# Score maxima spread over all slots with two transposes a unit, output projection over four units, its inverse root on VectorE, two batches per loop trip

### What is the reference?

```python
# x: (8, 1024, 512) float32; 16 heads of 32; FF = 2048
x = x + layernorm(attention(layernorm(x), Wqvk, Wo))
x = x + layernorm(ffn(layernorm(x), W1, b1, phases, w_real, w_imag, W2, b2))

def attention(h, Wqvk, Wo):
    q, v, k = split(h @ Wqvk)                     # (b, s, 16, 32) each
    scores = einsum('bshi,bthi->bsth', q, k)      # masked: t <= s only
    weights = softmax(scores / sqrt(512), axis=2)
    return einsum('bsth,bthi->bshi', weights, v).reshape(b, s, 512) @ Wo

def ffn(x, W1, b1, th, wr, wi, W2, b2):
    hidden = x @ W1 + b1
    q = hidden + (cos(th) * wr + sin(th) * wi) * wi * sin(th + 0.1 * hidden) * 0.1
    return relu(q) @ W2 + b2
```

### Which lines change?

There are five parts. First, the 38 pieces of a unit no longer lie in slots 0 to 15 of the unit ahead: 32 lie in its slots 3 to 19, and the last 6 in slots 0 to 2 of the unit itself. Second, the maxima are transposed and stored in two halves of 16 rows, the first in slot 12 of the unit ahead, the second in slot 3 of the unit itself, with semaphores of their own; the queries' tile is laid out by halves, and TensorE waits for the second half at slot 6. Third, the tiles of the output projection start every 8 slots and not every 5, so that they reach into a fourth unit, and the transposed outputs of group 0 have two places, one for even and one for odd batches. Fourth, the inverse root is computed on VectorE by eight one-column steps (an estimate from the bits and two refinements), spread over later slots for all but the last batches; GpSimd has no part in it any more. Fifth, the loop makes three trips of two batches, where it made six of one. Beside these, the first units' loads of q and k are issued one at a time earlier in the projection phase.

```diff
-PIECES_AT = dict(enumerate((3, 3, 3, 3, 2, 2, 1, 2, 2, 3, 2, 2, 3, 2, 2, 3)))
-MAX_AT = 17
+NEXT_AT = dict(enumerate((1, 2, 2, 2, 1, 3, 1, 3, 2, 3, 1, 3, 2, 2, 1, 2, 1), 3))
+OWN_AT = {0: 2, 1: 2, 2: 2}
+MAX_EARLY_AT, MAX_LATE_AT = 12, 3
 V_FREE_AT = LAG + 1
 Q_FREE_AT = LAST_OF_C[CH // QC - 1] + 1
 K_FREE_AT = max(k for k, (_c, j) in enumerate(STEPS) if j < TPC) + 1
-WO_AT = list(range(10, 10 + 5 * QT, 5))
+WO_AT = list(range(10, 10 + 8 * QT, 8))
 WO_AT_LAST = [10, 15, 20, 21, 25, 26, 28, 29]
 OWN_BANK = {3: 0, 4: 1, 5: 2, 6: 3}
-WO_STATS, WO_SMALL, WO_OUT, WO_STORE = 2, 2, 4, 5
-assert all(TURN_AT[t // TQ] < at < NS + TURN_AT[t // TQ] for t, at in enumerate(WO_AT))
-TAIL = WO_AT_LAST[-1] + WO_STORE + 1 - NS
-assert sum(PIECES_AT.values()) == len(PIECES)
+WO_STATS, WO_OUT, WO_STORE = 2, 6, 7
+LAST_OUT, LAST_STORE = 3, 4
+ROOT_STEPS = 8
+ROOT_AT = {(2, 1): (0,), (3, 0): (1,), (3, 1): (2,), (4, 0): (3,), (4, 1): (4,), (5, 0): (5,), (5, 1): (6,), (6, 0): (7,)}
+ROOT_BITS, ROOT_NEAR, ROOT_GAIN = 0x5F1FFFF9, 2.38924456, 0.703952253
+assert all(TURN_AT[t // TQ] < at < 2 * NS + TURN_AT[t // TQ] for t, at in enumerate(WO_AT))
+TAIL = WO_AT_LAST[-1] + LAST_STORE + 1 - NS
+assert sum(NEXT_AT.values()) + sum(OWN_AT.values()) == len(PIECES)
 FIRST_OF_SECOND = next(m for m, (i, _half, _heads, _n) in enumerate(PIECES) if i >= TPC)
-AHEAD = [("piece", m) for m in range(len(PIECES))] + [("max", 0)]
+assert sum(n for k, n in NEXT_AT.items() if k < MAX_EARLY_AT) >= FIRST_OF_SECOND
+SECOND_HALF_AT = LAST_OF_C[CH // QC - 1] + 1
+AHEAD = [("piece", m) for m in range(len(PIECES))] + [("max", 0), ("max", 1)]
...
-        self.nm_hi, self.nm_stored = sem("nm_hi"), sem("nm_stored")
+        self.nm_hi = [sem(f"nm_hi{half}") for half in range(CPB)]
+        self.nm_stored = [sem(f"nm_stored{half}") for half in range(CPB)]
...
-def store_max(sp, units, b):
+def store_max(sp, units, b, half):
     for part in range(2):
-        sp.dma_start(units.qp[b][KQ + part:KQ + part + 1, :, :], units.nm[:, part, :]).then_inc(units.nm_stored, 16)
+        sp.dma_start(units.qp[b][KQ + part:KQ + part + 1, half, :, :], units.nm[:, half, part, :]
+                     ).then_inc(units.nm_stored[half], 16)
...
-def turn_maxima(pe, units, out):
-    return pe.transpose(out[0:HPG * QT, 0:P], units.mx[:, :, :].rearrange("p h i -> p (h i)"), units.ident[:, :])
+def turn_maxima(pe, units, out, half):
+    return pe.transpose(out[0:HPG * TPC, 0:P], units.mx[:, half].rearrange("p h i -> p (h i)"), units.ident[:, :])
...
+def negative_maxima(dve, units, src, v, half):
+    dve.tensor_scalar(units.nm[:, half, 0, :], src[0:HPG * TPC, 0:P], -1 / MS, None, ALU.mult
+                      ).then_inc(units.nm_hi[half], 1)
+    dve.wait_ge(units.nm_hi[half], v + 1)
+    dve.scalar_tensor_tensor(units.nm[:, half, 1, :], src[0:HPG * TPC, 0:P], -1 / MS, units.nm[:, half, 0, :],
+                             ALU.mult, ALU.subtract).then_inc(units.released, 1)
...
-    FIRST_PIECES = (3, 3, 3, 3, 3, 3, 3, 3, 4, 4, 4, 3)
+    FIRST_PIECES = (3, 3, 3, 3, 3, 3, 3, 3, 4, 4, 4, 4)
...
-                def first_units(part):
+                def first_units(n, m):
+                    part = 2 * (n - LOAD_CHUNK) + (m == 6)
+                    if part < 0 or m not in (2, 6):
+                        return
                     if part == 0:
                         for s in stored:
                             sp.wait_ge(s, 16 * (QK // STAGE) * CPB + START)
-                    if part < 2:
-                        for c in range(CPB):
-                            load_qk(sp, units, qk_parts, 0, part, c, True)
-                            load_qk(sp, units, qk_parts, 0, part, c, False)
-                    elif part == 2:
+                    if part < 2 * 2 * CPB:
+                        load_qk(sp, units, qk_parts, 0, part // (2 * CPB), part // 2 % CPB, part % 2 == 0)
+                    elif part == 2 * 2 * CPB:
                         sp.wait_ge(v_stored, 16 * CPB + START)
                         for u in range(2):
...
+    def last_batch(self, b):
+        return (b == 0 and self.this and not self.after) or not self.this
     def shared_work(self):
         out = []
         for u, k in self.slots:
+            if self.this and (u > 0 or self.before):
+                n = sum(NEXT_AT.values()) + sum(OWN_AT.get(kk, 0) for kk in range(k))
+                out += [(u, k, "piece", u, m) for m in range(n, n + OWN_AT.get(k, 0))]
             if self.this and (u < UNITS - 1 or self.after):
-                n = sum(PIECES_AT.get(kk, 0) for kk in range(k))
-                out += [(u, k, "piece", u + 1, m) for m in range(n, n + PIECES_AT.get(k, 0))]
-                if k == MAX_AT:
+                n = sum(NEXT_AT.get(kk, 0) for kk in range(k))
+                out += [(u, k, "piece", u + 1, m) for m in range(n, n + NEXT_AT.get(k, 0))]
+                if k == MAX_EARLY_AT:
                     out.append((u, k, "max", u + 1, 0))
+            if self.this and (u > 0 or self.before) and k == MAX_LATE_AT:
+                out.append((u, k, "max", u, 1))
...
-        oT = sb("oT", [P, 2, GROUPS, SEQ], F16)
+        oT = sb("oT", [P, 2, GROUPS + 1, SEQ], F16)
         stats = sb("stats", [P, YR, 6])
         seen = sb("seen", [P, 1])
         mv = sb("mv", [P, YR, 2])
-        small = sb("small", [P, YR, 2])
-        half = sb("half", [P, 1])
+        root = sb("root", [P, YR, ROOT_STEPS])
...
+            def turned_group(g, batch_parity):
+                return GROUPS if g == 0 and batch_parity else g
             def run_all(engine, run):
-                run(0, FIRST)
-                with engine.Fori(1, BATCH - 1) as i:
-                    run(i, MIDDLE)
-                run(BATCH - 1, LAST)
-                run(BATCH, DRAIN)
+                run(0, FIRST, 0)
+                with engine.Fori(0, BATCH // 2 - 1) as pair:
+                    run(2 * pair + 1, MIDDLE, 1)
+                    run(2 * pair + 2, MIDDLE, 0)
+                run(BATCH - 1, LAST, 1)
+                run(BATCH, DRAIN, 0)
...
-                        for b, t in stage.tiles(u, k, WO_STORE):
+                        stored = [(b, t) for b, t in stage.tiles(u, k, WO_STORE) if not stage.last_batch(b)]
+                        stored += [(b, t) for b, t in stage.tiles(u, k, LAST_STORE) if stage.last_batch(b)]
+                        for b, t in stored:
...
-                        pe.wait_ge(max_ready, UNITS * i + unit + 1)
-                        last = turn_maxima(pe, units, pw[:, bank])
+                        if m == 0:
+                            early = next(n for n, it in enumerate(stage.work)
+                                         if it[2:] == ("piece", unit, FIRST_OF_SECOND - 1))
+                            pe.wait_ge(released, before + early + 1)
+                        else:
+                            pe.wait_ge(max_ready, UNITS * i + unit + 1)
+                        last = turn_maxima(pe, units, pw[:, bank], m)
...
+                    held = turned_group(g, (parity + b) % 2)
                     for w, a in PASSES:
-                        last = pe.matmul(projected(t, stage), oT[:, a, g, t * P:(t + 1) * P], wo[:, w, g, :],
+                        last = pe.matmul(projected(t, stage), oT[:, a, held, t * P:(t + 1) * P], wo[:, w, g, :],
...
-                        if k == 0:
-                            pe.wait_ge(nm_stored, 32 * v + 32)
+                        if k in (0, SECOND_HALF_AT):
+                            pe.wait_ge(nm_stored[int(k > 0)], 32 * v + 32)
...
+                def wo_root(i, t, step):
+                    n = QT * i + t
+                    v, y0, h0, y1, h1, slope, bow, y = (root[:, t % YR, c:c + 1] for c in range(ROOT_STEPS))
+                    g2 = ROOT_GAIN * ROOT_GAIN
+                    if step == 0:
+                        dve.wait_ge(mv_done, n + 1)
+                        dve.tensor_scalar(v, mv[:, t % YR, 1:2], eps, None, ALU.add).then_inc(root_step, 1)
+                        return
+                    dve.wait_ge(root_step, ROOT_STEPS * n + step)
+                    if step == 1:
+                        dve.tensor_scalar(y0.bitcast(I32), v.bitcast(I32), -0.5, float(ROOT_BITS), ALU.mult, ALU.add
+                                          ).then_inc(root_step, 1)
+                    elif step == 2:
+                        dve.tensor_scalar(h0, y0, y0, v, ALU.mult, ALU.mult).then_inc(root_step, 1)
+                    elif step == 3:
+                        dve.tensor_scalar(y1, h0, -ROOT_NEAR, y0, ALU.add, ALU.mult).then_inc(root_step, 1)
+                    elif step == 4:
+                        dve.tensor_scalar(h1, y1, y1, v, ALU.mult, ALU.mult).then_inc(root_step, 1)
+                    elif step == 5:
+                        dve.tensor_scalar(slope, h1, -ROOT_GAIN * g2 * g2 * 3 / 8, ROOT_GAIN * g2 * 10 / 8, ALU.mult,
+                                          ALU.add).then_inc(root_step, 1)
+                    elif step == 6:
```

(88 more changed lines are left out.)

37 lines of the change are left out of this document (16 added, 21 removed).

### What did one profiled run look like?

How to read it: one execution, slowest core, us unless ns; L and a number is a source line. 1 busy time by engine, 2 the same in 40 slices (tenths; PEclk the granted TensorE clock), 3 DMA queues, 4 the chain that set the end, 5 groups by cost and what they waited for, 6 DMA issues and landing times. The chain is left out here.

```text
span 3410.2 us, 76837 instructions
## 1 busy us (share of the span) xinstructions
PE 3194.2 (94%) x29988; PEld 1862.5 (55%) x29988; DVE 2246.6 (66%) x4217; ACT 2066.2 (61%) x2451; POOL 1324.5 (39%) x703
## 2 busy tenths in 40 slices
PE   6999998899899898989899979999999999999998
PEld 3444443666667676767666754444444444444443
DVE  5655455777777676767677745666666666666665
ACT  2323332988979797979798855555555555555554
POOL 1000000898979797989798960000000000000000
PEclk8999999999999999999999989999999999999999
DMA  4564852122222222222222231000000000000000
GB/s 139 183 216 146 246 188 95 46 65 80 66 84 63 85 59 88 66 79 67 76 77 73 66 110 57 25 25 25 25 25 25 25 25 25 25 25 25 25 25 25
DMA packets 193086, 246.67 MB, mean 72 GB/s; under 512 B 15936, under 2 KB 134912, under 8 KB 190592
## 3 DMA queue, kind: packets, MB, share of 16 engines
q1 hardware_dynamic: 192768, 242.24, 22.6%
HBM read 148.87 MB, written 92.80 MB: 71 GB/s over the span
## 5 line engine op out<-in xcount | busy, mean ns | idle before, releaser
L1338 POOL TENSOR_TENSOR a_prob_lo<-a_prob,a_prob_hi 128x2048 f16<-128x2048 f32 (+2 forms) x448 | 1191.8, 2690 | 175.8 <-ACT a_prob_hi L1244 174.3
L297 DVE TENSOR_REDUCE u_mx<-a_pw 128x4 f32<-128x512 f32 (+1 forms) x1178 | 730.0, 657 | 157.6 <-PE a_pw L283 118.8
L1234 ACT ACTIVATE a_prob<-a_pst,a_lift,w_exp_scale 128x1024 f32<-128x1024 f32 (+1 forms) x640 | 709.2, 1123 | 198.5 <-PE a_pst L1171 101.9
L1244 ACT ACTIVATE a_prob_hi<-a_prob 128x2048 f16<-128x2048 f32 (+2 forms) x448 | 583.4, 1302 | 0.0
L1655 ACT ACTIVATE f_hidden_work<-f_ph,w_turn,w_fold 128x512 f32<-128x512 f32 x256 | 199.1, 778 | 586.2 <-PE f_ph L1701 585.7
L1701 PE MATMUL f_ph<-f_xT,f_w 128*128 128x512 f16 x2304 | 528.7, 380 | 0.0
L1722 PE MATMUL f_py<-f_w,f_act 128*128 128x512 f16 x2280 | 523.3, 380 | 0.2
L1198 PE MATMUL a_acc<-u_vt,a_prob_hi 128*128 128x33 f16 x9216 | 466.5, 179 | 47.0 <-POOL a_prob_lo L1338 26.8
L1198 PEld LDWEIGHTS a_acc<-u_vt,a_prob_hi 128*128 128x128 f16 x9216 | 432.9, 97 | 127.8 <-DVE a_o L1275 27.9
L1171 PE MATMUL a_pst<-u_qp,u_kp 98*128 98x256 f16 (+1 forms) x2560 | 463.9, 267 | 37.4 <-issue 21.6
L215 POOL TENSOR_TENSOR s_ve<-s_mv,s_eps 128x4 f32<-128x4 f32 x31 | 8.8, 285 | 1245.6 <-DVE s_mv L201 1245.6
(11 more groups left out here) (182 smaller groups left out, 4031.8 us busy)
## 6 DMA issues: line engine op xcount, KB each, us to landing
qk_parts<-q_stage SPq DMA_DIRECT2D x128, 256.0 KB, 3.5
u_qp<-qk_parts SPq DMA_DIRECT2D x192, 128.0 KB, 2.7
u_kp<-qk_parts SPq DMA_DIRECT2D x192, 128.0 KB, 2.8
v_parts<-q_vstage SPq DMA_DIRECT2D x16, 1056.0 KB, 5.3
u_vt<-v_parts SPq DMA_DIRECT2D x32, 528.0 KB, 4.3
q_x<-in_L_attn_h_dram SPq DMA_DIRECT2D x16, 1024.0 KB, 10.2
q_raw<-in_L_ffn_W_dram SPq DMA_DIRECT2D x16, 1024.0 KB, 8.2
u_xr<-in_L_attn_h_dram SPq DMA_DIRECT2D x64, 256.0 KB, 3.0
```

Source lines behind the costliest of these rows:

```text
L297: dve.tensor_reduce(out, src[:, 0:n * len(heads)].rearrange("p (h n) -> p h n", n=n), AX_X, ALU.max).then_inc(units.released, 1)
L1234: act.activation(prob[:, k % PR, :, off:QC], pst[:, k % 2, :, off:QC], ACT.Exp, scale=exp_scale, bias=lift[:, :]).then_inc(exp_done, 1)
L1244: act.activation(prob_hi[:, first % HR:first % HR + steps, :, off:QC], prob[:, first % PR:first % PR + steps, :, off:QC], ACT.Copy).then_i ...
L1338: pool.tensor_tensor(prob_lo[:, first % HR:first % HR + steps, :, off:QC], prob[:, first % PR:first % PR + steps, :, off:QC], prob_hi[:, f ...
```

### What were the times without the change?

| What | Value |
|---|---|
| median of 3 runs | 3409.79 us (3408.65 to 3410.0) |
| profiled execution, own time | 3411.96 us |
| profiled execution, span | 3410.2 us |
| PE busy, whole span | 3194.2 us (94%) |
| DVE busy, whole span | 2246.6 us (66%) |
| ACT busy, whole span | 2066.2 us (61%) |
| POOL busy, whole span | 1324.5 us (39%) |

### Faster or slower?

Change in run time: -2.2%.

The changed kernel took 3332.71 us (median, 3331.45 to 3334.82) against 3409.22 us before (3408.34 to 3410.0): ratio 0.9776, 95% interval 0.9759 to 0.9793. It is faster by 76.5 us, where 35 had been forecast. The profiled execution has a span of 3332.8 us.

The account below looks back on a forecast made before the run. In attention TensorE was taken as nearest its limit, with no engine saturated and its missing tenth a sum of small waits. Terms of -13 - 25 - 7 + 10 = -35 us gave 3375 us, range 3348 to 3402 us.

Parts of the forecast that it names:

- the second term, the burst of reductions on VectorE: Attention: 38 reductions crowd sixteen slots; at about two pieces a slot, half of TensorE's 50 us of bank waits go, 25 us.
- The loop: Loop returns in attention: TensorE idles 4.3 us at each of five; three trips have two returns, so 13 us go.
- GpSimd relieved: Attention: the power leaves GpSimd's queue, 0.541 us a tile; of TensorE's 26.8 us waiting for low parts perhaps 7 go.
- The root's price: VectorE: eight one-column steps in 64 tiles add about 79 us; 10 us charged for delayed banks, late transpose included.
- The slower side: Attention: half of 79 us delays banks, second transpose costs 1 us in 31 units, only loop gains: 3468 us; slower 0.06.

### Why was the prediction wrong in size, and right in direction?

Forecast were 35 us less (3375 us, range 3348 to 3402); 76.5 us came. The step that failed is the second term, the burst of reductions on VectorE: half of 50 us of TensorE's bank waits had been expected to go, 25 us, and spreading the pieces and the tiles gave 56.8 us. A further 10.9 us came from the finer loads, which had no term.

With the loop of two batches and the finer loads in all kernels, the medians are:

| Root | Tiles | Pieces in 16 slots | Pieces over all slots, two transposes |
|---|---|---|---|
| GpSimd | every 5 slots | 3384.4 us | 3337.9 us |
| GpSimd | every 8 slots | 3360.6 us | 3327.6 us |
| VectorE | every 5 slots | not run | 3393.9 us |
| VectorE | every 8 slots | 3389.4 us | 3332.7 us (the change) |

**The main cause is the spread of the pieces, with the transposes in two halves.** Put alone on the kernel with the new loop and loads, it took the time from 3384.4 to 3337.9 us, 46.6 us less. Put on last, beside spread tiles and with the root on GpSimd, it took 33.0 us (3360.6 less 3327.6). In both orders that is more than the tiles' 10.2 or 23.8 us. With the root on VectorE, as in the change, neither spread does without the other: undoing the tiles gave back 61 us and undoing the pieces 57. One way from before to after goes: loop -14.3, loads -10.9, pieces -46.6, tiles -10.2, root on VectorE +5.1. These are differences of neighbouring medians, so that they sum to the whole (76.9 us) is no proof of them, and another order gives the parts other sizes. The last two steps are small: the intervals of the two kernels meet or overlap, though the runs themselves do not (3336.1 to 3340.5, 3326.2 to 3329.1, 3331.5 to 3334.8 us).

Step by step:

- **The loop: right.** Three returns fewer at 4.3 us had been put at 13 us; the loop alone gave 14.3. TensorE sat 21.6 us in front of the scores in five returns, and 8.7 us in two. The Trainium skill, "Runtime: NRT & Kernel Launch", section "Instruction fetch mechanics", says that a taken branch to a target out of the fetched pages has to fetch it before the engine goes on. The wait without a releaser at each return agrees; no run here shows the fetch itself.
- **The burst on VectorE: right mechanism, mis-sized.** Half of 50 us of TensorE's bank waits had been expected to go, 25 us; the pieces alone gave 46.6 and the tiles 10.2 more. Two things were too small. More than half went: with the pieces spread, the rows of bank waits at the pieces and at the transposes of the outputs fell from 53.5 us (35.4 and 18.1) to 14.1. And those waits are too small a measure of the stall. The waits view counts idle time behind a matmul's modelled end, but matmuls overlap: one lasts 0.38 us and the next starts 0.22 us after it, so a stall of up to the difference leaves no idle time. The table below takes the intervals between starts of matmuls instead. From each the first quartile of the intervals of its own form is subtracted, and what is left is put to the matmul that came late; the quartiles add up to about 1130 us in every kernel, the same work. An interval counts at the clock at its start. Quartiles of all kernels together or of each one alone move an entry by up to 6 us.

```
us, first to last exponential      length  late at     late at      of it ahead of   of it ahead
                                           half clock  full clock   the transposes   of the pieces
before                             1401.1     36.6       239.0          36.4             80.8
loop and loads                     1382.9     24.1       232.5          36.4             84.9
+ pieces spread                    1339.0     15.3       196.2           2.1             54.5
+ tiles spread                     1329.9     15.3       186.9           1.8             49.6
+ root on VectorE (the change)     1330.4     11.1       191.9           2.2             67.9
the change, tiles every 5 slots    1391.0     22.3       241.3           4.3            112.3
the change, pieces in 16 slots     1382.6     13.4       242.8          40.9             80.7
```

  Spreading the pieces took 34 us from the lateness ahead of the transposes of the outputs and 30 us from that ahead of the pieces themselves. Not all of it shortened the phase: lateness at full clock fell by 36 us in all, as some 28 us came back ahead of other matmuls (from 580 to 1960 us the waits view has 16.6 us for the projection bank and 5.9 us for the stores of maxima where it had none, and 33.0 us for low parts where it had 25.6). Another 8.8 us went in the stretches at half clock. The waits view had shown 18.1 us at the transposes. In the kernel with loop and loads, the transposes' matmuls (the line's own answer: duration minimum, median and maximum, then what its engine's idle time ended with, weight loads included):

```profile
L1141 PE MATMUL a_pw<-u_ident,a_o x256: 270/277/422, 605.7 to 1994.4; 128*128 128x128 f32 x128
...
  DVE u_mx L297: 28.1, 67
  issue: 24.4, 24
```

  With the pieces spread, where each slot with such a transpose (7, 9, 13 and 19) holds a single piece, and slots 7, 9 and 13 held two, three and two before:

```profile
L1180 PE MATMUL a_pw<-u_ident,a_o x256: 270/273/421, 603.5 to 1951.2; 128*128 128x128 f32 x128
...
  DVE u_nm L325: 0.5, 3
```

- **The clock: left out.** No term had been given to it. Of attention before, 94 us have a granted clock of half (1.2 GHz), and 20 us after. Two places of it can be read. One is around a loop return, 6.8 us each, 34 us in all. The kernel before, 934 to 944 us, across a return (busy times, clock 0.66), and the kernel with loop and loads, without a return there:

```profile
934.00:944.00 10.00, 6.94 (x73) 5.26 (x74) 3.24 (x5) 3.09 (x5) 7.78 (x4) 0.66 0.42 124
```

```profile
934.00:944.00 10.00, 9.01 (x128) 6.05 (x126) 7.60 (x18) 8.21 (x9) 8.20 (x6) 1.00 0.54 149
```

  The other is the last slots of a unit, 16 to 19, which had no pieces: twelve stretches, 41 us, where the kernel with the pieces spread has none. The kernel before near the ends of two units, at 854.7 and 893.0 us, each time with the stretch ahead of the fall:

```profile
846.60:850.00 3.40, 2.13 (x45) 1.76 (x44) 1.10 (x4) 3.40 (x3) 3.40 (x2) 1.00 0.07 18
850.10:853.50 3.40, 3.34 (x51) 3.04 (x48) 0.85 (x2) 3.40 (x4) 3.40 (x2) 0.51 0.11 37
884.10:887.50 3.40, 2.20 (x39) 1.66 (x35) 1.09 (x4) 3.40 (x4) 3.40 (x1) 1.00 0.24 74
887.60:891.00 3.40, 3.14 (x60) 2.94 (x61) 0.85 (x2) 3.40 (x3) 3.40 (x2) 0.50 0.01 2
```

  TensorE was busy for 2.13 and 2.20 us of the 3.40 us ahead of each fall, while ScalarE was busy throughout. The Trainium skill, "TensorE: Matmul & The Clock Gate", section "What's actually happening", says that the gate grants 1.2 or 2.4 GHz by how busy TensorE has been; both places agree, the clock having fallen behind these two stretches and around the 4.37 us of idle time at the return. What the clock itself cost is not separated. By the table the lateness in the stretches at half clock fell from 36.6 to 11.1 us, but 12.5 us of this went with the three loop returns, whose idle time is counted in the loop's term already, and no kernel changes the clock alone.
- **The loads: left out, 10.9 us.** The finer loads of the first units had not been given any time. Twelve loads issued at once held the DMA queue for 8 us, so that the store behind them was issued at 379.7 us and not from 370.4 us on; TensorE waited 5.96 us, and its clock was half for 6.8 us from 392.6 us on. The stores' time from issue to landing was not the reason: it was 9.5 to 8.4 us for the four behind the twelve loads, and 11.3 to 8.0 us for the same four with the finer ones.
- **GpSimd relieved: about right, but only against the root on VectorE.** 7 us had been expected from taking the power from its queue. With the root put back on GpSimd, TensorE's waits for low parts were 42.7 us, and 34.4 us in the change, 8.3 less; that they had been 26.8 us before, and so rose, is due to the other parts. But its bank waits at the pieces were 11.7 us with the root on GpSimd and 27.8 in the change, and attention took 1329.9 us against 1330.4: relief and price cancel.
- **The root's price: wrong as a constant.** 79 us of added work, 10 us of them on the path, had been forecast, 3 us net of the relief. The steps sum to 1.67 us a tile, 107 us in 64 tiles. The net cost depends on what stands around them: by medians 5.1 us with pieces and tiles spread, near the forecast in size, 28.8 us with the pieces in 16 slots (3389.4 less 3360.6), and 56.0 us with the tiles every 5 slots (3393.9 less 3337.9; there the steps stand two at a place, four in a row twice in a tile, which may be part of it). In that last kernel the lateness ahead of the pieces rose from 54.5 to 112.3 us.
- **The slower side** had been a late second transpose that stalls each unit and root steps ahead of bank releases. The two transposes cost little (2.1 us ahead of all 62 of them, in the same measure, and 6.8 us of waiting for their stores, against the 31 us feared); the root steps did what was feared, but only where the tiles or the pieces were crowded. The spread of the tiles, worth 23.8 us beside crowded pieces and 10.2 us beside spread ones, is what makes the root on VectorE affordable: with it there, the tiles are worth 61 us. Part of the tiles' worth lies at the loop returns, where TensorE idles 8.1 to 8.7 us in two returns in the kernels with tiles every 5 slots, and 4.8 to 5.8 us with tiles every 8.

How the gain of the spread pieces divides between the slots next to the output transposes, the use of slots 16 to 19, and the two halves was not tried.

### What carries over to other kernels?

Where one engine frees the banks of another in a fixed order, count its work slot by slot: here the same 38 reductions cost 46.6 us less (33.0 beside spread tiles) over all 20 slots, with a single one in each slot that used the banks for something else as well. Judge a pipelined TensorE by the intervals between starts, as stalls shorter than a matmul's tail show in no wait. And undo each part of a composite change with the others in both states: the root on VectorE cost 5, 29 or 56 us by its company, and undoing the spread of the tiles or of the pieces with it in place gave back 61 or 57 us, so that each looked like nearly the whole gain.

### What did the runs show of the hardware that had not been expected?

- A one-column VectorE step costs by its operands: 154 ns with two constants (L1348, L1358), 201 to 214 ns with one column as a scalar (L1344, L1354, L1361, L1364), 265 to 268 ns with two (L1351, L1356). The forecast had used 154 ns for all.
- Twelve loads of 128 KB issued in a row kept the DMA queue for 8 us, and stores behind them on the same queue had to wait for their issue; their 9.5 to 8.4 us from issue to landing were no longer than with the loads spread (11.3 to 8.0 us).
- A return of the loop left TensorE idle for 4.2 to 4.5 us in the kernel before, and for 2.9 us at each of the two returns in the changed kernel, whose body is twice as long. The body's length is not the reason: in the four kernels with this long body and tiles every 5 slots the two returns came to 8.1 to 8.7 us, in the four with tiles every 8 slots to 4.8 to 5.8 us. What in the work around the return makes the difference was not tried.
